# Router columns joined to the first product, routing chunks of 3, 4, 6 and 3 groups, and a final sum issued one group later

### What is the reference?

```python
x = x + attention(norm(x))   # w_i = q_i . sum_j adj_ij k_j / 16 ; softmax of w over the graph, times v
x = x + experts0(norm(x))    # 8 experts, 256 -> 512 -> 256, two per token, chosen by a router
x = x + gcn(norm(x))         # three times: h = adj @ (h @ W) + b, with ReLU behind the first two
x = x + experts1(norm(x))    # one of 16 experts per graph, chosen from the graph's mean; gate * (x @ We + be)
```

### What was edited?

1. The router columns (16) now lie beside z in the weight tile, and z and router columns are one product of 272 columns; v is a product of its own of 256. They alternate between two PSUM banks each, where z and v together used three in turn. ScalarE copies the router columns out, one copy a tile; VectorE did so once for two tiles.
2. The routing chunks have 3, 4, 6 and 3 groups in place of 3, 4, 5 and 4. The third chunk is routed from group 14 on in place of 13, and its later steps lie between the first expert items. The tiles that GpSimd scatters ahead of the six weight preparations are 6, 5, 5, 4, 4, 0 in place of 8, 4, 4, 4, 0, 0.
3. The table of items is made in two parts, with an item of VectorE's expert work between them for the second table.
4. In the second layer the final sum's second half of a group is issued in the next pass, behind the first biases of that pass. The gate's spread is placed between the two halves of the second product with the weights.

```diff
-CHUNK_G = (3, 4, 5, 4)
+CHUNK_G = (3, 4, 6, 3)
...
-        TILES_BEFORE_LOAD = (8, 4, 4, 4, 0, 0)
-        ROUTE_AT = (4, 8, 13)
+        TILES_BEFORE_LOAD = (6, 5, 5, 4, 4, 0)
+        ROUTE_AT = (4, 8, 14)
...
             def copy_zv(t):
-                act.wait_ge(zv_mm, t + 1)
-                act.activation(z_sb[:, t % GT], bank[2 + t % 3][:, 0:D], ACT.Copy, scale=mask[:, t:t + 1]
+                act.wait_ge(zg_mm, t + 1)
+                act.activation(z_sb[:, t % GT], z_bank[t % 2][:, 0:D], ACT.Copy, scale=mask[:, t:t + 1]
                                ).then_inc(z_ready, 1)
+                act.activation(xv_wg[:, t], z_bank[t % 2][:, D:V0], ACT.Copy).then_inc(xv_ready, 1)
+                act.wait_ge(v_mm, t + 1)
                 wait(act, x1_done, t // GT - 1)
-                act.activation(v_sb[:, t // GT % 2, t % GT], bank[2 + t % 3][:, D:2 * D], ACT.Copy
+                act.activation(v_sb[:, t // GT % 2, t % GT], v_bank[t % 2][:, 0:D], ACT.Copy
                                ).then_inc(v_ready, 1)
...
             def z_and_v(t):
                 pe.wait_ge(xnT_ready, t // 2 + 1)
-                wait(pe, v_ready, t - 2)
+                wait(pe, xv_ready, t - 1)
                 for k in range(KD):
-                    mm = pe.matmul(bank[2 + t % 3][:, :], xnT[:, t % GT, k], zvw[:, k, 0:2 * D],
+                    mm = pe.matmul(z_bank[t % 2][:, 0:V0], xnT[:, t % GT, k], zvw[:, k, 0:V0],
                                    start=(k == 0), stop=(k == KD - 1))
-                mm.then_inc(zv_mm, 1)
-
-            def gate_and_adj(t):
+                mm.then_inc(zg_mm, 1)
+                wait(pe, v_ready, t - 1)
+                for k in range(KD):
+                    mm = pe.matmul(v_bank[t % 2][:, 0:D], xnT[:, t % GT, k], zvw[:, k, V0:V0 + D],
+                                   start=(k == 0), stop=(k == KD - 1))
+                mm.then_inc(v_mm, 1)
+
+            def times_adj_a(t):
                 wait(pe, w_dot, t - 1)
-                wait(pe, xv_read, t // 2)
-                for k in range(KD):
-                    pe.matmul(bank56[:, t % 2, D:D + 2 * E0], xnT[:, t % GT, k], zvw[:, k, 2 * D:2 * D + 2 * E0],
-                              start=(k == 0), stop=(k == KD - 1))
...
             straight(1, 2, stage_f(True, True, False))
+            route_ranks(2)
             straight(2, 11, stage_f(True, True, True))
...
                     if cur:
                         times_adj(g, 0)
                         times_w(g, 0)
+                        times_adj(g, 1)
+                        times_w(g, 1, (0,))
                     if prev2:
                         spread_gate(gpp)
                     if cur:
-                        times_adj(g, 1)
-                        times_w(g, 1)
+                        times_w(g, 1, (1,))
...
             prob(GROUPS - 1)
-            route[2].slots()
             add_x1(GROUPS - 1)
             stats_x1(GROUPS - 1)
             straight(0, 1, stage_f(True, False, False))
+            route[2].near(1)
+            route[2].weigh(1)
             straight(1, 2, stage_f(True, True, False))
-            straight(2, 4, stage_f(True, True, True))
+            route[2].counts()
+            route[2].places()
+            straight(2, 3, stage_f(True, True, True))
+            route[2].slots()
+            straight(3, 4, stage_f(True, True, True))
...
-            items(1)
+            items_load(1)
             straight(15, 16, stage_f(True, True, True))
+            items_row(1)
+            straight(16, 17, stage_f(True, True, True))
             y_offsets()
...
-            def stage_c(nxt, cur, prev, prev2):
+            def stage_c(nxt, cur, prev, prev2, prev3):
                 def body(h, par):
...
                     if cur:
                         add_bias(g, 0)
-                    if prev2:
-                        take_gate(gpp)
+                    if prev3:
+                        finish(g3, 1)
                     if nxt:
                         add_x2(g1, 0)
                     if nxt:
                         add_x2(g1, 1)
                     if cur:
-                        add_bias(g, 1)
+                        add_bias(g, 1, (0,))
+                    if prev2:
+                        take_gate(gpp)
+                    if cur:
+                        add_bias(g, 1, (1,))
...
                     if prev:
                         graph_weight(gp)
-                    if prev2:
-                        finish(gpp, 1)
```

More of the change, by code:

```diff
@@ L56 @@
 ROWS = (E0 * REGION_T + MOST_PAD) * P
+V0 = D + 2 * E0
 WEIGHTS = 2 * KD * F0 + KF * D
@@ L286, in program @@
         bank.append(ctx.enter_context(nc.psum_tensor("bank7", [P, 512], F32)))
-        route_bank = (bank[1], bank[1], bank[1], bank[7])
+        z_bank, v_bank = (bank[2], bank[3]), (bank[4], bank[1])
+        RANKS = 160
         consts_in = sem("consts_in")
@@ L325, in program @@
         xnT_ready = sem("xnT_ready")
-        zv_mm = sem("zv_mm")
+        zg_mm = sem("zg_mm")
+        v_mm = sem("v_mm")
         z_ready = sem("z_ready")
@@ L330, in program @@
         w_dot = sem("w_dot")
-        xv_read = sem("xv_read")
+        xv_ready = sem("xv_ready")
         w_row = sem("w_row")
@@ L459, in _ @@
             load_x(1)
-            load(zvw[:, :, D:2 * D], by_k(wv), zv_w_in)
+            load(zvw[:, :, V0:V0 + D], by_k(wv), zv_w_in)
             load(wvT_stage, by_k(wvT), zv_w_in)
@@ L898, in _ @@
             exp_w(GROUPS - 1)
+            route_exp_of(2, 2)
             norm_x1(GROUPS - 2)
@@ L1042, in w_to_rows @@
                 wait(pe, p_col_done, g)
+                for part in range(FIRST):
+                    if g == ROUTE_AT[part] + 2:
+                        pe.wait_ge(rank_read, part + 1)
                 pe.matmul(bank[7][0:GT, 0:P], w_col[:, GT * g:GT * (g + 1)], ident, start=True, stop=True
@@ L1055, in route_ranks @@
                 n = CHUNK_T[part] * E0
+                if part < FIRST:
+                    pe.wait_ge(w_sub_done, ROUTE_AT[part] + 2)
+                    to = bank[7][:, RANKS:]
+                else:
+                    to = bank[7]
                 a = both[:, 0:CHUNK_T[part], :].rearrange("p t e -> p (t e)")
                 for c, triangle in enumerate(("ones", "before")):
-                    mm = pe.matmul(route_bank[part][:, c * n:(c + 1) * n], const_of(triangle), a, start=True, stop=True)
+                    mm = pe.matmul(to[:, c * n:(c + 1) * n], const_of(triangle), a, start=True, stop=True)
                 mm.then_inc(ranks_mm, 1)
@@ L1070, in _ @@
                     mm = pe.matmul(bank[1][:, (1 + b) * E0:(2 + b) * E0], wvT_stage[:, k, b * P:(b + 1) * P],
-                                   zvw[:, k, 2 * D:2 * D + E0], start=(k == 0), stop=(k == KD - 1))
+                                   zvw[:, k, D:D + E0], start=(k == 0), stop=(k == KD - 1))
             mm.then_inc(wvg_mm, 1)
@@ L1081, in _ @@
                 if i >= 1:
-                    gate_and_adj(2 * i - 1)
+                    times_adj_a(2 * i - 1)
+                if i % 2 and g - 2 in ROUTE_AT:
+                    pe.wait_ge(consts_in, 16 * CONSTS)
+                    route_ranks(ROUTE_AT.index(g - 2))
                 if i % 2 and g >= 1:
@@ L1087, in _ @@
                     w_to_rows(g - 1)
[L1088 to L1092, removed]
+                times_adj_a(2 * i)
+            times_adj_a(2 * i + 1)
             w_to_rows(GROUPS - 1)
@@ L1097, in _ @@
             pe.wait_ge(v_ready, TILES)
-            pe.wait_ge(rank_read, 3)
+            pe.wait_ge(rank_read, FIRST)
+            pe.wait_ge(p_col_done, GROUPS)
             def rows_transposes(i):
@@ L1320, in dot_w @@
                                          w_col[:, t:t + 1]).then_inc(w_dot, 1)
-                if t % 2:
-                    dve.tensor_copy(xv_wg[:, t - 1:t + 1, :], bank56[:, :, D:D + 2 * E0]).then_inc(xv_read, 1)
             def sub_max(g):
@@ L1373, in __init__ @@
                     self.all = slice(self.t0, self.t0 + self.T)
-                    self.bank = route_bank[part]
+                    self.bank = bank[7][:, RANKS:] if part < FIRST else bank[7]
                     self.a, self.b, self.c, self.p, self.both = (
@@ L1388, in logits @@
                     dve.wait_ge(rstd2_done, (self.t0 + self.T) // GT)
+                    dve.wait_ge(xv_ready, self.t0 + self.T)
                     dve.wait_ge(consts_in, 16 * CONSTS)
@@ L1554, in y_slots, with items_load @@
                     dve.tensor_copy(y_slot.rearrange("p t c -> p (t c)"), y_at[:, 0]).then_inc(y_placed, 1)
-            def items(part):
+            def items_load(part):
                 n, at = PART_ITEMS[part], part * FI
@@ L1565, in items, with items_row @@
                                        ALU.min, ALU.add))
+                step(dve.tensor_scalar(n_used[:, :], n_end[0:1, :], float(at + 1), None, ALU.add))
```

(42 more changed lines are left out.)

### What does the profiler show before the change?

One profiled execution on the slowest core, in us unless ns is written; L12 is line 12 of the kernel. 1 busy time (PEld: TensorE's weight loads), 2 busy tenths in 40 slices (PEclk: granted clock), 3 DMA queues, 4 the chain that ended last, 5 costly groups with the idle time before them and its releaser, 6 DMA issues.

```text
span 1394.8 us, 28447 instructions
## 1 busy us (share of the span) xinstructions
PE 1242.7 (89%) x7190; PEld 1010.5 (72%) x7191; DVE 795.4 (57%) x2186; ACT 530.5 (38%) x1084; POOL 566.4 (41%) x712
## 2 busy tenths in 40 slices
PE   7989997896999966999999999995899989898974
PEld 5555553785788855888888888884777777777762
DVE  2688878577634422444444444443577777777762
ACT  4656564441223311222333223331455444454530
POOL 3545776554454476033023202004445454454300
PEclk9999999899999987999999999998999999999996
DMA  9557665554565547344234333113257676676745
GB/s 310 165 165 231 205 193 174 178 157 146 161 192 160 190 162 214 98 146 143 83 116 143 102 98 98 55 54 98 82 162 204 201 215 184 207 212 192 193 116 172
DMA packets 172356, 222.33 MB, mean 159 GB/s; under 512 B 34176, under 2 KB 131200, under 8 KB 172288
## 3 DMA queue, kind: packets, MB, share of 16 engines
q1 hardware_dynamic: 133632, 129.29, 31.4%
q0 software_dynamic: 38656, 92.30, 21.7%
HBM read 159.00 MB, written 62.52 MB: 159 GB/s over the span
## 4 chain that ended last, share of the span: by engine, by line
PE 47%; DVE 7%; issue 3%; DMA 1%; POOL 1%; ACT 1%; SPq 1%; DVEq 0%; POOLq 0%
PE bank L1113 26%; PE bank L1203 8%; PE bank L1189 5%; PE bank L1241 4%; PE bank L1137 3%; DVE work L1750 2%; DVE w_lo L1825 1%; PE bank L1105 1%; PE bank L1215 1%; POOL work L754 1%; DVE st L1765 1%; DVE work L1757 1%; DVE w_lo L1831 1%; ACT xg L944 1%; DMA work<-xs_dram 0%
## 5 line engine op out<-in xcount | busy, mean ns | idle before, releaser
L881 ACT ACTIVATE hsT_hi<-bank 128x512 fp32r<-128x512 f32 x135 | 80.7, 598 | 375.4 <-PE bank L1137 372.4
L1674 DVE TENSOR_TENSOR work<-bank,work 128x512 f32<-128x512 f32 x135 | 93.4, 692 | 179.0 <-PE bank L1113 89.1
L1113 PE MATMUL bank<-w_hi,xsT_hi 128*128 x540 | 182.7, 420 | 0.0
L1203 PE MATMUL bank<-gw_sb,work 128*128 128x256 f32 x768 | 181.3, 386 | 0.0
L1113 PE MATMUL bank<-w_lo,xsT_hi 128*128 x540 | 171.0, 398 | 0.0
L1113 PE MATMUL bank<-w_hi,xsT_lo 128*128 x540 | 168.5, 393 | 0.0
L666 POOL DMA_DIRECT2D w_hi<-in_w x48 | 35.6, 758 | 298.2 <-PE bank L1113 296.3
L1203 PEld LDWEIGHTS bank<-gw_sb,work 128*128 128x128 f32 x768 | 141.7, 191 | 17.8 <-ACT work L939 0.2
L754 POOL DMA_INDIRECT work<-ys_dram,slot_now x128 | 124.2, 970 | 49.4 <-issue 36.0
L642 POOL DMA_INDIRECT xs_dram<-xg,slot_now x128 | 126.3, 987 | 38.2 <-issue 33.1
L1667 DVE TENSOR_TENSOR hsT_lo<-bank,hsT_hi 128x512 fp32r<-128x512 f32 x135 | 93.4, 692 | 76.6 <-ACT hsT_hi L881 75.7
(11 more groups left out here) (187 smaller groups left out, 2239.9 us busy)
## 6 DMA issues: line engine op xcount, KB each, us to landing
work<-in_we SPq DMA_DIRECT2D x128, 256.0 KB, 3.0
work<-in_w POOLq DMA_DIRECT2D x48, 512.0 KB, 4.4
w_hi<-in_w POOLq DMA_DIRECT2D x48, 512.0 KB, 5.6
work<-xs_dram SPq DMA_DIRECT2D x135, 128.0 KB
ys_dram<-work SPq DMA_DIRECT2D x135, 128.0 KB
work<-in_x SPq DMA_DIRECT2D x16, 512.0 KB, 5.5
x_dram<-work SPq DMA_DIRECT2D x16, 512.0 KB, 3.0
n_dram<-work SPq DMA_DIRECT2D x16, 512.0 KB, 3.4
```

The source lines that it names most:

```text
L881: act.activation(hsT_hi[:, i.slot], bank[0][:, :], ACT.Copy).then_inc(hsT_hi_ready, 1)
L1113: mm = pe.matmul(to, a[:, k * P:(k + 1) * P], w[:, ds(w_columns + k * n, n)], start=(a is hi and w is w_hi and k == 0), stop=(a is lo and ...
L1203: mm = pe.matmul(bank[2 + pair][:, j * D:(j + 1) * D], hT[:, 2 * pair + j, k], gw_sb[:, layer, k], start=(k == 0), stop=(k == KD - 1))
L1674: dve.tensor_tensor(h_sb[:, i.slot], bank[4 + i.slot][:, :], g_sb[:, i.slot], ALU.mult).then_inc(h_done, 1)
```

### How long did it take before?

| | before |
|---|---|
| median of three runs | 1399.48 us (1394.93 to 1406.48) |
| the profiled execution | 1396.51 us, span 1394.8 us |
| TensorE busy | 1242.7 us, 89% of the span |
| VectorE busy | 795.4 us, 57% |
| ScalarE busy | 530.5 us, 38% |
| GpSimd busy | 566.4 us, 41% |
| granted TensorE clock, mean | 0.962 of full speed |

### Did it help?

Change in run time: -2.5%.

The changed kernel takes 1367.65 us (median of four runs, 1365.06 to 1370.72), the kernel before in the same comparison 1398.79 us: a ratio of 0.975, 95% interval 0.972 to 0.979. It is faster by 31 us. The profiled execution took 1366.67 us, its span 1364.9 us, 29.9 us less than before.

A forecast was written before the change was run, and what follows sets the result against it. The prediction took TensorE to set the pace nearly everywhere, with the change acting where it waits. Its terms, 20 + 10 + 7 + 4 - 3 = 38 us saved, gave 1361 us, range 1340 to 1384.

The forecast's parts named there:

- the hand-over: Expert items: TensorE's one wait of 24.1 us for the last scatters; four tiles moved into GpSimd's gaps give 10 us.
- the first stage: First layer: two 16-column products a tile go into a wider one; could free 20 us over 64 tiles, credited 7 us.
- the second layer: TensorE's 28.3 us of ReLU waits in 16 groups: 1.6 us of VectorE work goes behind the bias; 20 us credited.
- the third chunk's routing: Now inside the first expert items, claimed to take back about 3 us.
- The rival: First layer: joined product's two banks and added ScalarE copy cost TensorE 1 us a tile, about 1425 us; slower chance 0.04.
- The item tables: Expert items: splitting the tables relieves part of TensorE's 13.3 us of waits for the low half, 4 us.

### Why was the prediction right in the whole and wrong in its largest term?

The kernel became faster by 31 us, from 1398.79 to 1367.65 us, by three parts that the traces and runs show apart: the hand-over between the two halves of the expert items lost 11.5 us of its wait; the first stage became 11.6 us shorter (in the two profiled executions); and the second layer 6.2 us. The forecast of 38 us less, 1361 us, named these three, the mechanism of each was right, and the sum was about 7 us too large because its largest term, 20 us for the second layer, brought 6.2. That it came so near is in part luck: of the 13.8 us missing there, the hand-over gave 1.5 back and the first stage 4.6, the latter with the third chunk's routing, which had been booked as a cost.

**The second layer, 20 us forecast, 6.2 measured: the mis-sized term.** The forecast took the 1.6 us of VectorE's final sum that stood ahead of the first bias out of each of 16 passes, and credited 20 of 25 us. Out of the way went some 1.4 us a pass: from the last gate step to the bias it was 1.75 and 1.67 us in two passes before and is 0.30 us after. The forecast did not count that the change moves the gate's spread, a product of four columns, out of TensorE's wait and into the middle of its second product. There it costs 0.50 us a pass; with the spread alone put back into the wait a pass took 22.58 us in place of 23.08, and the kernel 1358.35 us. What is left, 0.84 us a pass, is 11 us over the 13 or so passes of full length, and the new order alone in the kernel before made the second layer 11.3 us shorter (404.8 for 416.1 us) and the kernel 11.5 us faster. The rest went at the edge of VectorE's loop, between passes 7 and 8: in the changed kernel VectorE stood 3.65 us at the jump back, TensorE waited 4.88 us there, and its next products took 3.48 us in place of 2.05. With the eight passes written out instead of looped the stop was gone and the second layer 5.9 us shorter. 11.3 less 5.9 is 5.4, near the 6.2 us measured.

The kernel before goes through the same loop without such a stop (0.25 us at the jump), and in the kernel before with the new order alone none shows (VectorE waits 0.81 us for TensorE there); all five kernels with the changed earlier stages and the loop have it, 2.9 to 4.1 us. So the stop comes with what was changed ahead of the second layer, and the jump is what costs it; what in the earlier code decides was not tried. In each of the five a packet of 8 KB of the profile's queue for instructions lands inside the stop, which ends 1.50 to 1.53 us later; in the kernel before, none comes from 1.3 us ahead of the jump until 13 us behind it. The Trainium skill ("Runtime: NRT & Kernel Launch", Instruction fetch mechanics) says that a taken branch whose target is outside the fetched window has to wait for it to be fetched. The traces agree: the time goes at the jump, leaves with it, and ends behind such a packet. That the packet is VectorE's own is inferred from these times, since the trace names no engine for it.

**The hand-over, 10 us forecast, 11.5 measured: right.** The last scatters were issued after the last weight preparation, and four tiles of two scatters at 1.25 us now go ahead of it. With the chunks of before alone the wait went from 12.6 back to 22.7 us and the kernel to 1375.25 us.

**The first stage, 7 us forecast for the joined product, about 7 measured.** The forecast saw that the 16-column products cost some 20 us of TensorE and that other engines would keep part of it. TensorE saves 0.38 us a tile, 24 us in all, and its two waits for VectorE's softmax steps grew from 12.6 to 29.2 us. With the products apart alone the first expert product came 6.9 us later, where five traces of the changed first stage lie within 1.7 us, and the kernel took 1372.48 us, 4.8 us more, with intervals that overlap. The rival, that two banks and ScalarE's added copy would make TensorE wait a microsecond more a tile, did not come: TensorE's idle time ahead of the products of 272 and 256 columns is 0.4 us in the whole stage.

**The routing of the third chunk, forecast to cost 3 us, gave instead.** The forecast booked only that its steps now stand between the first items. It missed that they left the end of the first stage: with the products apart, and so with the routing's move, the first expert product still came 4.7 us sooner than before, and 10.7 us sooner than in a second trace of the same first stage. TensorE's wait ahead of it, for VectorE's low half of the second item's rows, went from 5.02 us (in both traces) to 3.10 us. That the other 2.8 us too are the routing's is argued only, since these two traces of one code differ by 6 us. The items from there to the hand-over took 1.3 us more.

**The item tables, 4 us forecast: 2.4 us at their place, nothing in the sum.** The forecast wanted to relieve part of TensorE's 13.3 us of waits for the low half (`hsT_lo`, the part of an item's inner values that VectorE makes) by making the item table in two parts. At the table's own place it did. TensorE's wait behind the table's steps, before, and behind the first of its two parts, after (behind the second it did not wait):

```profile
328.37 0.75 PE L1113 MATMUL bank<-w_hi,hsT_hi 128*128 x4 [2.88 <-DVE hsT_lo L1667]
```

```profile
319.21 0.75 PE L1129 MATMUL bank<-w_hi,hsT_hi 128*128 x4 [0.44 <-DVE hsT_lo L1690]
```

The sum of these waits still went from 13.3 to 15.3 us, because the longest of them are elsewhere: VectorE's small operations run for some 2.3 us, not 0.17, while GpSimd subtracts the weights' halves. In the timeline of the changed kernel, VectorE:

```profile
328.62 2.31 DVE L1544 SCALAR_TENSOR_TENSOR y_from<-taken,cst 128x8 f32<-128x8 f32 x1
330.96 2.26 DVE L1546 SCALAR_TENSOR_TENSOR y_off<-start,cst 128x8 f32<-128x8 f32 x1
333.25 0.17 DVE L1548 TENSOR_TENSOR n_f<-n_end,n_f 128x8 f32<-128x8 f32 x1
```

and GpSimd in the same microseconds:

```profile
326.17 7.02 POOL L676 TENSOR_TENSOR w_lo<-work,w_hi 128x1024 fp32r<-128x1024 f32 x3 [2.36 <-issue]
```

Each such subtraction takes 2.34 us, and as soon as the three are over (333.19) an operation of the same size takes 0.17 us. The Trainium skill ("SBUF — State Buffer", Who interferes with whom) says that a VectorE instruction with two inputs in SBUF contends with a GpSimd instruction that reads SBUF; these rows agree. The change moved which steps meet the subtraction: the wait was 6.56 us at one place before (slots of the results' rows), and the waits are 4.72 us (the fourth chunk's routing) and 5.46 us (the steps above) at two places after.

**What stays open.** With the order of before in the second layer alone put back, the changed kernel took 1386.68 us, 19 us more, and its second layer 430.2 us where the kernel before, in the same order, took 416.1. About 3 us of that is the stop at the jump; most of the rest goes with a lower granted clock (1.2 GHz in place of 2.4) in part of seven passes, against one pass before: 16 products behind a wait of 2.08 us took 3.54 us there, and 2.05 us in most passes of the kernel before. Six of the seven came behind waits of 2.0 to 2.5 us and one behind the stop; in the kernel before five waits of 2.1 to 2.4 us in a row were followed by the full clock, and the one pass with the lower clock had a wait of 1.67 us. Why was not settled. In the changed kernel, where that wait is about 1 us, the full passes had the lower clock only behind the stop.

### What carries over to other kernels?

Price a moved instruction at both ends: a tiny product that was free in a wait cost 0.50 us a pass in the middle of an accumulation, more than a third of what the move gave. When one engine is relieved, look in the trace for the engine that will be late next, and credit only up to there: 24 us saved on TensorE made the stage about 7 us shorter. And look at the jumps of a loop in each new profile, since code that was not touched can get a stop of 4 us there.

### What was unexpected in the hardware?

- VectorE stood 2.9 to 4.1 us at one jump back of its loop in every kernel with changed code ahead of it, and 0.25 us in the kernel before; without the jump it did not stand. Each of these stops ended 1.50 to 1.53 us after an 8 KB packet of the instruction queue.
- The same TensorE wait of 2.08 us was followed by products at the full clock in each pass of the second layer of one kernel that had it, and by products at a lower clock in some passes of another (16 products in 2.05 or 3.54 us).
- A VectorE operation on 128x8 elements took 2.3 us beside GpSimd's subtraction and 0.17 us behind it.
